# The last addition of a two-layer image kernel: GpSimd additions or accumulating transfers

### What is the reference?

```python
# x: (4, 256, 160, 160) f32
key_sm = softmax(v, axis=1); q_sm = softmax(v, axis=2)          # v = x as (B, C, N)
vq  = einsum('bcn,bdn->bcd', v, q_sm)
out = gamma * einsum('bcn,bcd->bnd', key_sm, vq).reshape(B, C, H, W) + x
y   = einsum('bchw,oc->bohw', out, conv_w) + conv_b             # layer 0
ll, lh, hl, hh = haar_dwt(y)
fused = relu(bn1(conv1x1(concat([ll, lh, hl, hh]), fusion_w)))   # 256 channels, 80 x 80
spatial_out = sigmoid(conv7x7([mean_c(fused), max_c(fused)])) * fused
channel_out = sigmoid(mlp(mean_hw) + mlp(max_hw)) * spatial_out
projected = relu(bn2(conv1x1(channel_out, proj_w)))              # 1024 channels
reconstructed = haar_idwt(*split(projected, 4))                 # sums and differences of 4 quarters
return reconstructed + y
```

### What was edited?

ScalarE's y goes straight to its place in the output, and the scratch tensor and its reloads are gone. In the last stage the GpSimd queue issues, for each unit and half, one transfer of 640 KB which adds the result in SBUF to what the output already holds, and waits for the store of y to have landed. There are five result buffers in place of three, and VectorE's share of the last addition is gone.

```diff
-RESULTS = 3
-Y_SLOTS = 4
+RESULTS = 5
...
-            more_y = [sb(f"more_y{k}", [P, TILES, C], F32, area) for k in range(Y_SLOTS - 2)]
...
         def store_y(s):
...
-                    sp.dma_start(y_dram[s // 2][:, t * POS:(t + 1) * POS], y_out[t][:]).then_inc(y_stored[t], 16)
+                    sp.dma_start(out[s // 2][:, t * POS:(t + 1) * POS], y_out[t][:]).then_inc(y_stored[t], 16)
...
-            sp.wait_ge(keys_ready, S * PIECES)
-            load_y(0)
-            load_y(1)
-
-            for t in range(CT):
-                sp.wait_ge(attn_done[t], S * JC)
-            for u in range(2, Y_SLOTS):
-                load_y(u)
             store_y(LAST_OWN)
-            for u in range(OWN):
-                for t in range(CT):
-                    sp.wait_ge(added[t], u + 1)
-                    last_half = u == LAST_U and t == CT - 1
-                    for first, end in ((0, LAST_SHARE), (LAST_SHARE, JC)) if last_half else ((0, JC),):
-                        if first:
-                            sp.wait_ge(last_added, 1)
-                        sp.dma_start(out[u][:, t * POS + first * C:t * POS + end * C].rearrange("p (r c) -> p r c", c=C),
-                                     result_rows(u, t)[:, first:end]).then_inc(out_stored[u % RESULTS], 16)
-                if u + Y_SLOTS < OWN:
-                    load_y(u + Y_SLOTS)
...
-            dve.tensor_tensor(r, y_rows(LAST_U)[:, CT - 1, LAST_SHARE:JC], r, ALU.add).then_inc(last_added, 1)
...
             for u in range(OWN):
-                pool.wait_ge(y_loaded[u % Y_SLOTS], 16 * fills(u, Y_SLOTS))
                 for t in range(CT):
+                    pool.wait_ge(y_stored[t], 16 * (u + 1))
                     pool.wait_ge(haar_done[t], u + 1)
-                    share = LAST_SHARE if u == LAST_U and t == CT - 1 else JC
-                    r = result_rows(u, t)[:, 0:share]
-                    pool.tensor_tensor(r, y_rows(u)[:, t, 0:share], r, ALU.add).then_inc(added[t], 1)
+                    pool.dma_start(out[u][:, t * POS:(t + 1) * POS], result_of(u, t),
+                                   accum_op=ALU.add).then_inc(out_stored[u % RESULTS], 16)
```

More of the change, by code:

```diff
@@ L84, in build @@
           map_scales, identity, out):
-    y_dram = nc.dram_tensor("y_scratch", [OWN, P, CT * POS], F32).ap()
     sig_dram = nc.dram_tensor("sig_scratch", [H2, W2], F32).ap()
@@ L223, in build @@
         pos_loaded = sems("pos_loaded", 2)
-        y_loaded = sems("y_loaded", Y_SLOTS)
         sig_loaded = sems("sig_loaded", GATES - 1)
@@ L315, in build @@
         haar_done = sems("haar_done", CT)
-        added = sems("added", CT)
-        last_added = sem("last_added")
         block = ctx.enter_context(nc.Block())
@@ L325, in slot4 @@
             return slot(k).rearrange("p (t r) c -> p t r c", t=CT)
[L328 to L333, removed]
         def key_hi_of(s):
@@ L431, in build, with result_of @@
         LATE_OWN = own_of(STAGE2_PIECES).start
[L433 to L438, removed]
+        def result_of(u, t):
+            return result[u % RESULTS][:, t].rearrange("p a n -> p (a n)")
         @block.sync
@@ L524, in _ @@
                     load_sig(GATE_AT[s])
-            def load_y(u):
-                for t in range(CT):
-                    sp.wait_ge(y_stored[t], 16 * (u + 1))
-                sp.dma_start(y_slot(u), y_dram[u]).then_inc(y_loaded[u % Y_SLOTS], 16)
-            sp.wait_ge(keys_ready, S * PIECES)
-            load_y(0)
-            load_y(1)
-            for t in range(CT):
-                sp.wait_ge(attn_done[t], S * JC)
-            for u in range(2, Y_SLOTS):
-                load_y(u)
-            store_y(LAST_OWN)
-            for u in range(OWN):
-                for t in range(CT):
-                    sp.wait_ge(added[t], u + 1)
-                    last_half = u == LAST_U and t == CT - 1
-                    for first, end in ((0, LAST_SHARE), (LAST_SHARE, JC)) if last_half else ((0, JC),):
-                        if first:
-                            sp.wait_ge(last_added, 1)
-                        sp.dma_start(out[u][:, t * POS + first * C:t * POS + end * C].rearrange("p (r c) -> p r c", c=C),
-                                     result_rows(u, t)[:, first:end]).then_inc(out_stored[u % RESULTS], 16)
-                if u + Y_SLOTS < OWN:
-                    load_y(u + Y_SLOTS)
+            store_y(LAST_OWN)
             for k in range(RESULTS):
-                sp.wait_ge(out_stored[k], 16 * (CT * len(range(k, OWN, RESULTS)) + (k == LAST_U % RESULTS)))
+                sp.wait_ge(out_stored[k], 16 * CT * len(range(k, OWN, RESULTS)))
         @block.vector
@@ L919, in _ @@
                     butterfly(u, t)
-            dve.wait_ge(y_loaded[LAST_U % Y_SLOTS], 16 * fills(LAST_U, Y_SLOTS))
-            dve.wait_ge(haar_done[CT - 1], OWN)
-            r = result_rows(LAST_U, CT - 1)[:, LAST_SHARE:JC]
-            dve.tensor_tensor(r, y_rows(LAST_U)[:, CT - 1, LAST_SHARE:JC], r, ALU.add).then_inc(last_added, 1)
         @block.gpsimd
```

### What did one profiled run look like?

How to read it: one execution, slowest core, us unless ns; L and a number is a source line. 1 busy time by engine, 2 the same in 40 slices (tenths; PEclk the granted TensorE clock), 3 DMA queues, 4 the chain that set the end, 5 groups by cost and what they waited for, 6 DMA issues and landing times.

```text
span 833.5 us, 11714 instructions; the slowest of 8 cores (817.5 to 833.5 us)
## 1 busy us (share of the span) xinstructions
PE 694.9 (83%) x4555; PEld 655.1 (79%) x4555; DVE 661.6 (79%) x823; ACT 382.5 (46%) x520; POOL 419.4 (50%) x151
## 2 busy tenths in 40 slices
PE   1867796876887789999999899989999998997720
PEld 0656685765776779999999899989999998997720
DVE  6899999999999783847465767576757466999998
ACT  2233433342434545655645466545655534853430
POOL 2756765564756552636354445444544410355654
PEclk9989999898988999999999999999999998999975
DMA  8623423232325435355462734373435108276633
GB/s 244 191 82 127 126 78 112 63 109 81 116 75 181 128 132 191 129 187 168 159 209 98 232 132 170 132 250 135 153 128 208 78 1 262 117 252 231 228 140 126
DMA packets 72501, 124.23 MB, mean 149 GB/s; under 512 B 2736, under 2 KB 63296, under 8 KB 69376
## 3 DMA queue, kind: packets, MB, share of 16 engines
q1 hardware_dynamic: 72448, 123.51, 43.9%
HBM read 97.26 MB, written 26.23 MB: 148 GB/s over the span
## 4 chain that ended last, share of the span: by engine, by line
PE 55%; DVE 35%; DMA 4%; issue 3%; POOL 1%; ACT 0%; DVEq 0%; SPq 0%; POOLq 0%
PE psum L1371 38%; DVE tile_max L630 10%; DVE pairs L900 9%; PE psum L1280 9%; DVE row_lo L614 6%; PE psum L1285 3%; DMA load_ring<-in_x_keys 2%; DVE result L906 2%; PE psum L1424 2%; PE psum L1311 1%; DVE load_ring L703 1%; PE psum L1257 1%; PE psum L1265 1%; DMA early_rows<-in_x_rows 1%; DVE maps L781 1%
## 5 line engine op out<-in xcount | busy, mean ns | idle before, releaser
L973 POOL TENSOR_TENSOR key_lo<-load_ring,key_hi 128x1024 fp32r<-128x1024 f32 (+1 forms) x57 | 109.1, 1932 | 183.2 <-ACT key_hi L1084 183.2
L1371 PE MATMUL psum<-vq_hi,key_hi 128*128 128x258 f32 x380 | 108.5, 286 | 1.1 <-ACT key_maxT L1048 1.1
L1371 PE MATMUL psum<-vq_hi,key_lo 128*128 128x258 f32 x380 | 108.0, 284 | 0.0
L1371 PE MATMUL psum<-vq_lo,key_hi 128*128 128x258 f32 x380 | 107.8, 284 | 0.0
L762 DVE RECIPROCAL attn_inv<-psum 128x2 f32<-128x2 f32 x100 | 17.1, 171 | 109.0 <-PE psum L1371 109.0
L1371 PE MATMUL psum<-o_hi,g_hi 128*128 128x320 f32 x320 | 102.9, 322 | 0.0
L1371 PE MATMUL psum<-o_lo,g_hi 128*128 128x320 f32 x320 | 99.5, 311 | 0.0
L1371 PE MATMUL psum<-o_hi,g_lo 128*128 128x320 f32 x320 | 99.4, 311 | 0.0
L979 POOL TENSOR_TENSOR o_lo<-out,o_hi 128x1280 fp32r<-128x1280 f32 x20 | 76.8, 3841 | 27.6 <-ACT o_hi L1092 27.6
L766 DVE SCALAR_TENSOR_TENSOR out<-psum,attn_inv,out 128x256 f32<-128x256 f32 x200 | 87.7, 480 | 3.7 <-DVE attn_inv L762 0.2
L1371 PE MATMUL psum<-fused_split,p_hi 128*128 128x320 f32 x320 | 74.1, 321 | 11.7 <-ACT comp L1217 11.7
(11 more groups left out here) (185 smaller groups left out, 2064.8 us busy)
## 6 DMA issues: line engine op xcount, KB each, us to landing
out<-in_x_pos SPq DMA_DIRECT2D x20, 1280.0 KB, 6.8
load_ring<-in_x_keys SPq DMA_DIRECT2D x20, 1280.0 KB, 7.4
load_ring<-in_x_rows SPq DMA_DIRECT2D x10, 1280.0 KB, 6.6
y_scratch<-y_out SPq DMA_DIRECT2D x20, 640.0 KB, 3.1
out<-result SPq DMA_DIRECT2D x19, 640.0 KB, 3.7
load_ring<-y_scratch SPq DMA_DIRECT2D x6, 1280.0 KB, 8.4
late_rows<-in_x_rows SPq DMA_DIRECT2D x5, 1280.0 KB, 6.3
early_rows<-in_x_rows SPq DMA_DIRECT2D x4, 1280.0 KB, 6.5
```

Source lines behind the costliest of these rows:

```text
L973: pool.tensor_tensor(piece_of(by_place(key_lo_of(s)), n), piece_of(slot4(s % 2), n), piece_of(by_place(key_hi_of(s)), n).bitcast(F32), ALU ...
L1371: last = pe.matmul(dst, a, x, start=(n == 0), stop=(n == 3 * len(pairs_) - 1))
```

### What were the times without the change?

| | |
|---|---|
| time, median of 2 runs | 837.0 us (835.35 to 838.65) |
| the profiled execution: time, span | 835.91 us, 833.5 us |
| spans of the cores | 817.5 to 833.5 us |
| busy: PE, DVE, ACT, POOL | 83%, 79%, 46%, 50% |
| chain that ended last, by engine | PE 55%, DVE 35%, DMA 4%, issue 3% |
| its largest lines | PE L1371 38%, DVE tile_max L630 10%, DVE pairs L900 9% |
| DVE pairs L900, 128x640 f32, x40 | 80.5 us busy, 2055 ns mean |
| 719 to 775 us: PE, DVE, ACT, POOL busy of 56 us | 50.49, 55.06, 28.18, 32.97 us |
| 775 to 822 us: the same, of 47 us | 17.65, 46.06, 12.86, 26.22 us |
| HBM read, written | 97.26 MB, 26.23 MB |

### Did it help?

Change in run time: -3.3%.

The changed kernel takes 807.1 us (median of 11 runs, 802.3 to 809.7) where the kernel before took 834.6 us (median of 10, 831.1 to 838.7): a ratio of 0.9665 with a 95% interval of 0.9641 to 0.969. The profiled execution's span is 803.4 us. All eight cores became faster (790.1 to 803.4 us).

What follows compares the result with a forecast made beforehand. VectorE's pairs, slowed by GpSimd additions, bound the last stage; without them TensorE finishes at 787 us, but the accumulating queue from 721 ends the span near 801, plus 2.4 us: 803 us, range 788 to 836.

Steps and rivals of the forecast that it cites:

- Contention: Last stage: VectorE and GpSimd keep each other from SBUF; each GpSimd addition costs VectorE about 2.5 us, twenty 50 us.
- TensorE next: Last stage without the additions: TensorE slower than VectorE's 3.3 us per half, needing 3.5 to 3.6 us for 24 matmuls.
- the last butterfly: End of the last stage: eighteen halves take 65 us to 783, then some 4 us for last activation and butterfly: 787 us.
- A gain of 1 to 2 us before the stage: On the way into the last stage: the reload of y leaves, saving perhaps 1 to 2 us.
- The accumulating transfer at 3.5 to 4.3 us: Last stage, DMA engines: each 640 KB accumulating transfer estimated at 3.5 to 4.3 us when they follow one another.
- the queue as the last thing that ends: End of the span: twenty accumulating transfers from 721 us end near 800 us; the queue ends the span at about 801.
- VectorE running ahead of it: Last stage: five result buffers let VectorE run ahead of the transfers, but the end waits for the last transfer.
- a little behind TensorE: Last stage: the transfer queue runs slightly slower than TensorE and ends the span at about 801 us.
- a plain transfer at 3 to 4 us: Basis for the transfer estimate: 640 KB cost the DMA engines 3 to 4 us one way, from landing times.
- The strongest way to the other side: Last stage: accumulating at a third of the plain rate or worse, 6 us each, about 845 us; slower by over 2%: 0.14.
- Five result buffers: Last stage: five buffers let VectorE run ahead, but the end still waits for the last transfer.

### Why was the prediction right, and which terms were off?

The main cause of the measured gain is that GpSimd's additions are gone. The last stage makes twenty halves, pieces of 640 KB of the output. In each of them GpSimd's addition kept VectorE waiting for about 2.5 us, and VectorE set the pace of the stage. From the first to the last result instruction the stage took 109.9 us before and 66.6 us after. With additions of the same size put back on GpSimd, on tiles nothing uses, the changed kernel took 839.9 us in one run, 5 us more than the kernel before; with the additions left out of the kernel before, reloads and all (y is then missing in the output), that took 788.6 us in one run.

The prediction was 803 us, in a range of 788 to 836, with a chance of 0.74 for faster by over 2%. Measured were 807.1 us, against 834.6 before. Step by step:

- Contention, read from a pairs instruction that was long beside an addition: right. I put it at 2.5 us for each of 20 halves; the pairs instructions before average 2055 ns, and 822 after, which is 2.47 us for the two of a half. The timeline of the changed kernel with additions put back shows how it goes: an addition ran from 720.67 to 723.94 us, and the VectorE instruction begun at 720.86, 0.82 us long by itself, took 3.78 us and ended 0.7 us after the addition. In the kernel before, an addition ended at 723.00 us and the second pairs instruction at 723.68, again 0.7 us later. Both ends fit a wait until the addition is over, and not a VectorE that runs slower beside GpSimd. The Trainium skill says this in SBUF — State Buffer, Who interferes with whom: a VectorE instruction with two SBUF inputs and a GpSimd instruction that reads SBUF exclude each other. The trace agrees, and 3.78 us against 0.82 is the number.
- TensorE next, at 3.5 to 3.6 us for a half, and the last butterfly (pairs and result) done at 787 us: right in kind, and some 4 us late. Its 462 matmuls in 68.04 us without a wait are 3.53 us for 24 of them. The last result ended at 783.2 us, and the last transfer was issued at 783.7 us.
- A gain of 1 to 2 us before the stage, from the reloads that leave: not there. The stage starts at a median of 709.0 us over the cores before and 709.2 after. No row showed that the reloads lengthened a wait. The term did not enter the sum for the 803 us.
- The accumulating transfer at 3.5 to 4.3 us, the queue as the last thing that ends, VectorE running ahead of it: right, and this is what takes 12 to 18 us of the possible gain back (with plain stores in its place the kernel took 794.8 us, and the kernel before without its additions 788.6). It costs the DMA engines 4.18 us (83.6 us for twenty), and new ones come 3.46 us apart on average, so the backlog grows at every half: the first transfer lands after 7.0 us and the last after 18.5. The span ended 20 us after the last result, where the prediction had 14, although it also called the queue "a little behind TensorE". With plain stores from the same queue (y is then missing in the output) a transfer costs 1.63 us, lands in 3.3 us, and the kernel took 794.8 us.
- The size of that term gives 2.4 of the 4 us between 803 and 807. The sum had the queue from 721 to about 801 us, 80 us; it took 85.3, from 718.1 to 803.4. Another 1.5 us lie between the profiled execution, 805.6 us, and the median.
- That 3.5 to 4.3 us held was luck. It was built on a plain transfer at 3 to 4 us, with little more for the adding. The 3 to 4 us were times to landing: the engines are busy for 1.63 us of the 3.3 us to landing. And the adding is not a small extra: with it a transfer costs 2.6 times as much. The two errors cancelled. In Collectives: The Full Stack, The bandwidth ceiling: the fold count and why AG ≠ RS ≠ AR, the Trainium skill says that ReduceScatter runs at half the rate of AllGather because its add needs two source reads. Carried over to this transfer, twice 1.63 us is 3.3 us, an estimate by that page, and below TensorE's 3.52 us; by it no lasting queue would have formed. The measurement decides: 4.18 us on average.
- The strongest way to the other side was a transfer at a third of the plain rate, priced at 6 us and 845 us in all. Its condition nearly came true, a factor of 2.6. But 6 us at a third of the rate means a plain transfer of 2 us, and the sum beside it used 3 to 4; at the measured 1.63 us a third of the rate would be 4.9 us. The risk had been weighed from landing times, and they are no rate.
- Five result buffers do not matter for the end. With three, VectorE waited 3.2 us for buffers and the time was 810.4 us (ratio 0.9701, interval 0.966 to 0.9742), not to be told from 807.1, as the DMA engines never ran out of work.

The whole of it, in the spans of the two slowest cores: 43.3 us gained between the first and the last result, 15.4 lost behind the last result, where before the store needed 5.6 us and now the queue needs 21.0.

### What carries over to other kernels?

If an engine off the critical path runs element-wise work, look at the durations of the bottleneck engine's instructions beside it, minimum against mean (here 817 ns against 2055 ns): the price of GpSimd's work stood in VectorE's rows. Work moved into transfers is cheap as long as a transfer costs the DMA engines less than the time between two of them; above that the rest piles up and is paid at the end, and more buffers only move the wait. Take the cost of a transfer from the queue's share of the engines' time, and not from its time to landing.

### What did the runs show of the hardware that I had not expected?

- An accumulating transfer of 640 KB from SBUF to HBM occupies the 16 DMA engines for 4.18 us on average, a plain one for 1.63 us, with the same packets and bytes on the same queue. It is as dear when it does not queue: with transfers 5.8 us apart the queue took 10.1% of 837.7 us, 4.23 us each.
- The price is not the same throughout. In the kernel after, the slowest core (6) and the one that ended first (3) show, in the same columns as above (the last two are the DMA share and GB/s):

```profile
core 6: us, PE busy (x) PEld busy (x) DVE busy (x) ACT busy (x) POOL busy (x), PEclk, DMA share, GB/s
740.00:780.00 40.00, 39.22 (x268) 38.96 (x266) 35.34 (x47) 28.17 (x46) 9.52 (x11) 1.00 1.04 160
794.00:798.00 4.00, 0.00 (x0) 0.00 (x0) 0.00 (x0) 0.00 (x0) 0.00 (x0) 0.50 1.04 210
```

```profile
core 3: us, PE busy (x) PEld busy (x) DVE busy (x) ACT busy (x) POOL busy (x), PEclk, DMA share, GB/s
780.00:786.00 6.00, 0.00 (x0) 0.00 (x0) 0.00 (x0) 0.00 (x0) 0.00 (x0) 0.50 1.00 154
```

  At 210 GB/s and a share of 1.04, 640 KB occupy the engines for 3.2 us, twice the plain price. Cores 2 and 5 too reach 206 and 210 GB/s from 790 to 794 us, near their ends; core 3, the first to end, still moves 154 just before its end. That fits cores slowing each other while they all accumulate, so 4.18 us may be the price with all eight at it. No run with fewer cores tests this, and it stays open.
- GpSimd is busy for 0.87 us with the issue of an accumulating transfer and for 0.53 us with that of a plain one. VectorE's pairs and results beside these issues are no longer than 0.83 us: issuing from GpSimd did not hold VectorE up.
- A GpSimd addition delays whichever VectorE addition begins beside it: pairs in the kernel before, results when the addition comes an issue later.
